# Layernorm shift products on GpSimd, low halves of q and k on VectorE, loops written out, in an adaLN transformer block

### What does this kernel compute?

```python
mod = (silu(c) @ wmod).reshape(8, 6, 1, 256)
sa, ca, ga, sb, cb, gb = (mod[:, i] for i in range(6))
ga, gb = (sign(g) * maximum(abs(g), 0.25) for g in (ga, gb))
h = layernorm(x) * (1 + ca) + sa
x = x + ga * attn(h)
h = layernorm(x) * (1 + cb) + sb
x = x + gb * ffn(h)

def attn(x):                                    # B, S, D, H = 8, 512, 256, 16
    pos_k, pos_q = split_heads(sin_cos_table(S, D) @ w_pos.T)
    xn = layernorm(x) * gamma + beta
    tok_k, tok_q, tok_v = split(xn @ w_tok.T)
    a = (tok_q @ tok_k.T + pos_q @ pos_k.T) / (1 / sqrt(2 * dh))
    a = softmax(a + bias_table[rel])            # per head, over the keys
    return a @ tok_v

def ffn(x):                                     # fp4_linear quantises both operands in blocks of 16
    return fp4_linear(silu(fp4_linear(x, w_gate)) * fp4_linear(x, w_up), w_down)
```

### What does the change do?

The low half of q and k of batches 1 to 7 is made by DVE with one instruction, psM times the scale minus the high half, after ACT's high half; ACT's copy to QF and POOL's subtraction are gone for those batches, and the bank is freed by DVE. The product of the negated mean and the reciprocal deviation (nm), two for each prepared batch, moves from one DVE instruction to two on POOL behind the power. The row of the high half of the maxima is stored by ACT's own DMA queue right behind its copy, instead of by SP after the low half. ACT evacuates the outputs before the middle heads' exponential instead of after it. The second centring is done in two parts, two tiles at the end of a window and two at the start of the next. SP issues the load of group 0 before the maxima of group 2. Five of the loops over windows, one on each engine, are written out.

```diff
--- before.py
+++ after.py
@@ -127,6 +127,7 @@
         ve = sb("ve", [P, QT])
         rs = sb("rs", [P, QT])
         nm = sb("nm", [P, QT])
+        neg = sb("neg", [P, QT])
         half = sb("half", [P, QT])
         eps = sb("eps", [P, 1])
         svec = sb("svec", [P, 1])
@@ -262,8 +263,8 @@
         pos_loaded = sem("pos_loaded")
 
         x_loaded, modl_loaded, xres_loaded, ga_loaded = (sem(f"{n}_loaded") for n in ("x", "modl", "xres", "ga"))
-        ln_nm, ln_st, ln_mv, ln_ve, ln_rs, ln_xhat, ln_mul, ln_mul_dve, ln_h, ln_xn = (sem(f"ln_{n}") for n in (
-            "nm", "st", "mv", "ve", "rs", "xhat", "mul", "mul_dve", "h", "xn"))
+        ln_neg, ln_nm, ln_st, ln_mv, ln_ve, ln_rs, ln_xhat, ln_mul, ln_mul_dve, ln_h, ln_xn = (sem(f"ln_{n}") for n in (
+            "neg", "nm", "st", "mv", "ve", "rs", "xhat", "mul", "mul_dve", "h", "xn"))
         misc_ready, misc_free = sem("misc_ready"), sem("misc_free")
         split_hi, split_lo = sem("split_hi"), sem("split_lo")
         pos_hi, pos_lo = sem("pos_hi"), sem("pos_lo")
@@ -353,7 +354,7 @@
 
             for j in range(QT):
                 step(0, j, lambda d: j + d >= 0)
-            with eng.Fori(1, B - 1) as i:
+            for i in range(1, B - 1):
                 for j in range(QT):
                     step(i, j, lambda d: True)
             for j in range(QT):
@@ -385,8 +386,12 @@
 
             eng.wait_ge(ln_xhat, QT * B)
             eng.wait_ge(misc_ready, misc(B - 2, "m1") + 1)
-            eng.wait_ge(split_lo, NG * B)
+            eng.wait_ge(misc_free, misc(B - 2, "p3") + 1)
             eng.wait_ge(ln_h, QT * B)
+
+        def m_row(g, low):
+            r = ROWS_S + low
+            return QS[r:r + 1, HG * g:HG * (g + 1), :].rearrange("p h (t n) -> p (h t) n", n=P)
 
         def split(b, g):
 
@@ -473,7 +478,10 @@
             def qk_out(b, g):
                 wait(sp, qk_loaded[g], 64 * b)
                 settled(sp)
-                sp.wait_ge(split_lo, split(b, g) + 1)
+                if b:
+                    sp.wait_ge(misc_free, misc(b - 1, f"p{g}") + 1)
+                else:
+                    sp.wait_ge(split_lo, g + 1)
                 settled(sp)
                 sp.dma_start(qk_d[g].rearrange("a s p n -> (s p) a n"), QHL[:, g % 2])\
                     .then_inc(split_stored[g % 2], 16)
@@ -511,9 +519,7 @@
 
 
                 sp.wait_ge(m_lo, b * NG + g + 1)
-                for r, t in ((ROWS_S, MH), (ROWS_S + 1, ML)):
-                    dst = QS[r:r + 1, HG * g:HG * (g + 1), :].rearrange("p h (t n) -> p (h t) n", n=P)
-                    sp.dma_start(dst, t[:, :]).then_inc(m_loaded, 16)
+                sp.dma_start(m_row(g, 1), ML[:, :]).then_inc(m_loaded, 16)
 
             for g in range(NG):
                 qk_in(0, g)
@@ -568,9 +574,9 @@
                 sp.dma_start(GA, mod_d[b, 2 * D:3 * D].partition_broadcast(P)).then_inc(ga_loaded, 16)
                 if not last:
                     qk_out(b + 1, 0)
+                    qk_in(b + 1, 0)
                 m_in(b, 2)
                 if not last:
-                    qk_in(b + 1, 0)
                     qk_out(b + 1, 1)
                     qk_in(b + 1, 1)
                 m_in(b, 3)
@@ -585,7 +591,7 @@
             sp.wait_ge(mods_stored, 32)
             sp.wait_ge(su_ready, 20)
             sp_window(0, True, True, False)
-            with sp.Fori(1, B - 2) as b:
+            for b in range(1, B - 2):
                 sp_window(b, False, True, False)
             sp_window(B - 2, False, False, False)
             preparation_done(sp)
@@ -651,8 +657,13 @@
                 nc.gpsimd.tensor_scalar(ve[:, :], mv[:, :, 1], EPS, None, ALU.add).then_inc(ln_ve, 1)
                 if centred:
                     pool.wait_ge(*centred)
+                    nc.gpsimd.tensor_scalar(neg[:, :], mv[:, :, 0], -1.0, None, ALU.mult).then_inc(ln_neg, 1)
                 pool.wait_ge(ln_ve, n + 1)
                 nc.gpsimd.tensor_tensor(rs[:, :], ve[:, :], half[:, :], ALU.pow).then_inc(ln_rs, 1)
+                if centred:
+                    pool.wait_ge(ln_neg, n - 3)
+                    pool.wait_ge(ln_rs, n + 1)
+                    nc.gpsimd.tensor_tensor(nm[:, :], neg[:, :], rs[:, :], ALU.mult).then_inc(ln_nm, 1)
 
             def modulate(b, t):
 
@@ -778,9 +789,6 @@
                 if u == 4 and not last:
                     for kc in range(KC):
                         x_low(kc, misc(b, f"xT{kc}"))
-                for what, k, g, idx in uses(b, u - 1, last):
-                    if what == "p":
-                        qk_low(k, g, idx)
                 if prep:
                     if u == 5:
                         rstd(2 * (b + 2), (ln_xn, QT * (b + 2)))
@@ -800,7 +808,7 @@
                 pool.wait_ge(h_loaded[g], 16)
             for u in range(4):
                 add_bias(0, u)
-            with pool.Fori(0, B - 2) as b:
+            for b in range(0, B - 2):
                 window(b, True)
             window(B - 2, False)
             def f_rstd(t):
@@ -960,8 +968,9 @@
                 else:
                     act.wait_ge(split_stored[g % 2], 16 * split_turn(b, g))
                 nc.scalar.activation(QHL[:, g % 2, 0], bank, ACT.Copy, scale=svec_down[:, 0:1]).then_inc(split_hi, 1)
-                wait(act, split_lo, split(b, g))
-                nc.scalar.activation(QF[:, :], bank, ACT.Copy, scale=svec_down[:, 0:1]).then_inc(misc_free, 1)
+                if bank is not psM:
+                    wait(act, split_lo, split(b, g))
+                    nc.scalar.activation(QF[:, :], bank, ACT.Copy, scale=svec_down[:, 0:1]).then_inc(misc_free, 1)
 
             def evac_v(b, n, idx, bank=psM):
                 act.wait_ge(misc_ready, idx + 1)
@@ -977,6 +986,10 @@
                 nc.scalar.activation(MH[:, :], psM[0:HG * QT, 0:P], ACT.Copy, scale=-1.0).then_inc(m_hi, 1)
                 wait(act, m_lo, k)
                 nc.scalar.activation(MF[:, :], psM[0:HG * QT, 0:P], ACT.Copy, scale=-1.0).then_inc(misc_free, 1)
+                act.wait_ge(m_hi, k + 1)
+                if b:
+                    act.wait_ge(st_outer[1], (b - 1) * UNITS + QT * (g + 1))
+                act.dma_start(m_row(g, 0), MH[:, :]).then_inc(m_loaded, 16)
 
             def take_values(b, t, idx):
 
@@ -1063,6 +1076,8 @@
 
             def attend(b, u, last, prep=False):
                 nb, v, n = unit(b, u)
+                if u == 2 and 0 < b < B - 1:
+                    centre_in(Xn, 2 * b - 1, ALL[2:4], ln_xn)
                 for o in range(2):
                     if bias_on_pe(v, o):
                         act.wait_ge(st_outer[o], n + 1)
@@ -1070,6 +1085,8 @@
                     else:
                         act.wait_ge(biased_outer[o], biases_on_dve(nb, v, o))
                         exp_biased(PT[:, v % 2, o, :], exp_outer[o])
+                    if o == 1 and u >= QT and u % QT == 0:
+                        evac_out(b, u // QT - 1)
                     if not last or not late(b, u + 1):
                         copy_middle(*unit(b, u + 1)[0:2], o + 1)
                 if late(nb, v):
@@ -1077,8 +1094,6 @@
                 else:
                     act.wait_ge(biased_pool, 2 * n + 2)
                 exp_biased(middle(v % QT), exp_pool)
-                if u >= QT and u % QT == 0:
-                    evac_out(b, u // QT - 1)
                 if not last and UNITS - 2 <= u:
                     t = u - UNITS + 2
                     take_values(b + 1, t, misc(b, f"v{t // 2}"))
@@ -1096,7 +1111,7 @@
                         act.wait_ge(misc_ready, misc(b, "xT1") + 1)
                     centre_in(X, 2 * b, ALL[2 * (u - 6):][:2], ln_xhat)
                 if prep and u == 17:
-                    centre_in(Xn, 2 * b + 1, ALL, ln_xn)
+                    centre_in(Xn, 2 * b + 1, ALL[0:2], ln_xn)
 
             ALL = range(QT)
 
@@ -1109,7 +1124,7 @@
                 copy_middle(0, 0, j)
             for u in range(2):
                 attend(0, u, False)
-            with act.Fori(0, B - 2) as b:
+            for b in range(0, B - 2):
                 window(b, True)
             window(B - 2, False)
             def f_evac_xT(t, s):
@@ -1223,6 +1238,7 @@
                 last.then_inc(ln_st, len(tiles))
 
             def aggregate(n):
+                wait(dve, ln_rs, n)
                 dve.wait_ge(ln_st, QT * (n + 1))
                 settled(dve)
                 for t in ALL:
@@ -1403,14 +1419,13 @@
                 nc.vector.tensor_tensor(dst, o[:, :, :, 0:DH], RL[:, :, :].unsqueeze(3).broadcast_to([P, QT, HG, DH]),
                                         ALU.mult).then_inc(misc_free, 1)
 
-            def shift_of(b, second, centred):
-
-                n = 2 * (b + 2) + second
-                dve.wait_ge(ln_rs, n + 1)
-                dve.wait_ge(*centred)
-                nc.vector.scalar_tensor_tensor(out=nm[:, :], in0=mv[:, :, 0], scalar=-1.0, in1=rs[:, :], op0=ALU.mult,
```

(19 more changed lines are left out.)

### What does the profiler show before the change?

How to read it: one execution, slowest core, us unless ns; L and a number is a source line. 1 busy time by engine, 2 the same in 40 slices (tenths; PEclk the granted TensorE clock), 3 DMA queues, 4 the chain that set the end, 5 groups by cost and what they waited for, 6 DMA issues and landing times. The chain is left out here.

```text
span 936.0 us, 18400 instructions
## 1 busy us (share of the span) xinstructions
PE 789.8 (84%) x4020; PEld 348.7 (37%) x4020; DVE 818.7 (87%) x2146; ACT 659.2 (70%) x1283; POOL 667.9 (71%) x689
## 2 busy tenths in 40 slices
PE   3545888889988988988988988987679999999996
PEld 1222222323323332332322323321245565556664
DVE  2799899989988988988988988998589999999983
ACT  3341699989998998998998898985544454444441
POOL 2357687988987987987987987682366666666662
PEclk9876899999999999999999999997999999999999
DMA  8886212122122132122122112120022212211210
GB/s 298 273 273 188 64 35 80 59 85 74 53 93 71 36 101 77 42 97 70 55 97 68 57 62 71 55 85 13 6 74 60 61 49 84 70 60 37 90 40 23
DMA packets 58235, 76.90 MB, mean 82 GB/s; under 512 B 8168, under 2 KB 48752, under 8 KB 58176
## 3 DMA queue, kind: packets, MB, share of 16 engines
q1 hardware_dynamic: 53120, 63.74, 22.3%
q10 hardware_dynamic: 5056, 12.59, 3.8%
HBM read 58.08 MB, written 17.97 MB: 81 GB/s over the span
## 5 line engine op out<-in xcount | busy, mean ns | idle before, releaser
L1354 DVE CUSTOM_DVE_ANT_0 PS<-PS,arena 128x512 f32<-128x512 f32 x512 | 342.7, 708 | 2.9 <-PE PS L1728 2.5
L1728 PE MATMUL PS<-KS,QS 112*128 112x512 f16 x512 | 198.0, 394 | 49.3 <-DMA KS<-qk_d 25.5
L1047 ACT ACTIVATE PT<-PT 128x512 f32<-128x512 f32 (+1 forms) x288 | 206.4, 719 | 11.0 <-DVE PT L1380 9.8
L1380 DVE TENSOR_TENSOR PT<-PS,arena 128x512 f32<-128x512 f32 x224 | 153.5, 687 | 45.4 <-PE PS L1765 32.7
L1765 PE MATMUL PS<-QS,KS 114*128 114x512 f16 x512 | 165.5, 386 | 22.4 <-ACT PM L1055 10.8
L697 POOL TENSOR_TENSOR PT<-PT,arena 128x512 f32<-128x512 f32 x120 | 151.8, 1273 | 23.6 <-ACT PT L1055 23.4
L1782 PE MATMUL PS<-PT,Vc 128*32 128x512 f32 x768 | 139.1, 615 | 23.7 <-ACT OT L1044 13.6
L697 POOL TENSOR_TENSOR PM<-PM,arena 128x512 f32<-128x512 f32 x120 | 150.5, 1271 | 9.1 <-ACT PM L1055 9.1
L1860 PE MATMUL PS<-WGU,Vn 128*128 128x512 f16 (+1 forms) x576 | 126.0, 365 | 5.2 <-DVE arena L1564 2.9
L1728 PEld LDWEIGHTS PS<-KS,QS 112*128 112x128 f16 x512 | 49.6, 97 | 204.1 <-DVE mx L1354 92.2
L1901 PE MATMUL PS<-WDN,arena 128*128 128x256 f32 (+1 forms) x384 | 100.7, 392 | 1.9 <-ACT arena L1157 1.9
(11 more groups left out here) (174 smaller groups left out, 1357.7 us busy)
## 6 DMA issues: line engine op xcount, KB each, us to landing
qk_d<-QHL SPq DMA_DIRECT2D x32, 256.0 KB, 2.1
QS<-qk_d SPq DMA_DIRECT2D x64, 128.0 KB, 2.7
KS<-qk_d SPq DMA_DIRECT2D x64, 128.0 KB, 2.7
arena<-rows_h ACTq DMA_DIRECT2D x4, 1792.0 KB, 11.6
X<-x SPq DMA_DIRECT2D x8, 512.0 KB, 3.6
MODL<-mod_d SPq DMA_DIRECT2D x16, 256.0 KB, 3.6
wraw<-x SPq DMA_DIRECT2D x8, 512.0 KB, 3.6
x_d<-wraw SPq DMA_DIRECT2D x8, 512.0 KB, 2.9
```

What stands on the lines that cost most here:

```text
L1047: nc.scalar.activation(p, p, ACT.Exp).then_inc(done, 1)
L1354: nc.vector.tensor_tensor_reduce(out=score_bank(N_S * g + t), in0=score_bank(N_S * g + t), in1=G[:, HG * g + t // QT, x0:x0 + S][:, ::-1], ...
L1380: nc.vector.tensor_tensor(PT[:, u % 2, o, :], psT[:, o, :], H32[:, HG * g + OUTER[o], y0:y0 + S][:, ::-1], ALU.add)\
L1728: nc.tensor.matmul(score_bank(N_S * g + t), QS[0:ROWS_S, h, P * qt:P * (qt + 1)], KS[0:ROWS_S, h, :], start=True, stop=True).then_inc(s_re ...
```

### How fast was the old version?

| | us |
|---|---|
| median of three runs | 943.49 (941.97 to 943.94) |
| the profiled execution: its own time | 938.07 |
| span of its trace | 936.0 |
| DVE busy over the span | 818.7 (87%) |
| PE busy | 789.8 (84%) |
| POOL busy | 667.9 (71%) |
| ACT busy | 659.2 (70%) |

### What was expected?

No single engine was taken as saturated by far in attention; DVE and ACT left 47 and 48 us idle. The sum 16.6 - 10 - 8 - 4, some 5.5 us off 943.5, gave 938 us, range 923 to 954.

### Did it help?

The edit saved 1.4% of the run time.

The changed kernel takes 929.07 us (median of 4 runs, 926.95 to 933.03) beside 943.72 us for the kernel before: 14.6 us less, ratio 0.9862 with a 95% interval of 0.9824 to 0.9901.

A forecast was written before the change was run, and what follows sets the result against it.

The forecast's parts named there:

- window-end step: Attention window ends: splitting the run of four centring activations on ACT and unrolling a loop branch gives 10 us back.
- step on the keys: TensorE's waits for reloaded keys: low half straight from PSUM and an earlier load give 8 us back.
- step on the early evacuation: DVE's 26.4 us of waits for transposed scores: earlier output evacuation and 19 us less on ACT take perhaps 4 us.
- charge to DVE: DVE in attention: 28 low halves add 20.8 us, 12 shift products leave with 4.2 us; 16.6 us gained, counted in full.
- The rival, 958 us: Attention: gaps stay, DVE's 16.6 us count in full, time near 958 us; chance of slower 0.33.

### Why was the prediction right, and where its sum was off?

The forecast was a small gain, 943.5 to 938 us. It came out as a gain, 14.6 us instead of 5.5. The direction was right, and its largest term, 10 us at the window ends, is near the 10.3 us that the loops alone took off; the cause named there was half wrong, and the sizes of the other steps were not confirmed. That they came out together on the right side is in part luck.

**The main cause of the gain is the writing out of the loops.** The kernel before with nothing changed but its six loops took 934.39 us, 10.3 us less than the 944.69 us beside it. In the trace of before, DVE stood for 2.2 to 2.7 us at each of five window ends with nothing in the profile that it waited for:

```profile
473.08 0.14 DVE L1354 DVE_READ_ACCUMULATOR2_ANT mx<- 128x1 f32 x1
475.66 0.69 DVE L1380 TENSOR_TENSOR PT<-PS,arena 128x512 f32<-128x512 f32 x1 [2.44 <-issue]
```

The trace has a fetch of instructions in this gap. Among the DMA queues of the stretch 473.22 to 475.66 us stands one packet of a queue called instruction:

```profile
q14 instruction: 1, 0.01, 0.8%
```

It starts at 473.60 us and moves 8 KB; DVE goes on 2.06 us later. Each of the five gaps holds one such packet, and DVE goes on 2.06 to 2.17 us after its start. In the changed kernel with its loops kept the five gaps are 1.45 to 1.67 us, and the time from packet to restart is 1.98 to 2.18 us there, as each packet starts 0.3 to 0.6 us before DVE has run out of work. With DVE's loop alone written out the gaps are gone, and this queue has 19 packets in 146 to 640 us instead of 34. So the fetch at the loop's end is the likely cause of the gap; that nothing else in those 2 us holds DVE is inferred from the ten like intervals. The Trainium skill, Runtime: NRT & Kernel Launch, section Instruction fetch mechanics, says that a taken branch to a target outside the instruction window forces a fetch of that page before the engine goes on. By that rule the trace agrees, with one packet in each gap.

The gap is more than its price. Written out on DVE alone, a window at full clock shrinks from 71.8 to 71.3 us and the kernel takes 938.44 us; DVE then waits 1.3 us longer for TensorE in it. Written out on all engines the window is 70.8 us, so the other engines' loops weigh about as much as DVE's; which of them, and by what, wasn't tested.

**The window-end step of the prediction: size near, cause half wrong.** It put 10 us there, for two things together, the branch and the run of four centring activations on ACT. With the loops written out alone that run was still whole, and the gap was gone and 10.3 us with it. With the centring put back into one run the changed kernel took 929.95 us, the same as with it split. So the gap belongs to the loop's end. The row above pointed there already: the releaser was called issue and not ACT.

**The step on the keys: right in direction, its 8 us not confirmed.** TensorE's 11.3 us of waits for reloaded keys are gone. With SP's old order of loads put back alone the kernel took 932.74 us, 3.7 us more (some 6 at the same mean clock, an estimate), with 0.8 us of that wait in each window, where it was about 2.0. With the low halves made by ACT and POOL again it took 938.79 us, 9.7 us more, but by another wait: in SP's new order the low row of the maxima queues behind loads that wait for the slower halves (10.6 us of waits of TensorE), and the granted clock fell to 0.63 for 3 us behind one of them. A part of those 9.7 us is the price of new order and old halves together, which never stood in the kernel before, so they don't size the step.

**The step on the early evacuation: right in direction.** With ACT's lighter load it got 4 us; put back alone it costs 6.8 us (935.88 us), 0.6 us in a window.

**The prices of pieces put back are prices in the changed kernel only.** With the low halves or the evacuation alone as before, the kernel is slower (938.79 and 935.88 us) than the kernel before with just its loops written out (934.39 us), which has none of these pieces. In windows at full clock it is the same with SP's order: 71.0, 71.4 and 71.6 us beside 70.8. So these pieces are tuned to one another, and their prices can't be added up into the gain.

**The charge to DVE, 16.6 us of new work counted in full, is the step that no run confirms.** DVE's busy time grew by 11.9 us over the span (818.7 to 830.6), although 28 low halves of 751 ns came and 12 shift products of 346 ns went, 16.9 us by their durations. The prediction also missed 18.0 us in which DVE stands before the low half waiting for ACT's high half:

```profile
DVE QHL L1426 <- ACT QHL L970: 18.0, 26, 1.5
```

Its idle time from 146 to 640 us still fell from 46.9 to 34.7 us, because the waits for transposed scores (26.4 to 8.5 us) and the loop ends (12.0 to 0) gave more than the new wait took. Whether the new work was a price is open. With the loops written out, all the rest of the change leaves a window at 70.8 us while DVE's busy time in it grows from 65.0 to 66.4 us, so it nets to nothing there. That fits a charge that vanished in DVE's idle time. It fits as well a charge of 1.4 us a window that was paid and made up for by SP's order (0.8 us a window when put back) and the evacuation (0.6 us), and TensorE did wait longer for DVE's maxima, 24.8 us instead of 12.2. The run that would tell, the low halves on DVE and nothing else changed in the kernel before, wasn't made.

**The parts don't add up.** Alone the loops give 10.3 us and the rest 7.3, together 14.6. At full clock a window takes 71.8 us before, 70.8 with the loops, 71.1 with the rest and 70.8 with both; the loops alone already reach it. The remaining 5.3 us between the medians with the loops alone and with all are not seen in attention: in the two traces, with two falls of the clock each, the last store of x1_d came at 673.04 us with the loops alone and at 674.76 with all. The difference stands behind it, in the feed-forward part, where both have the same number of instructions on every engine: 260.9 us at a mean granted clock of 0.97 beside 256.4 at 0.99. Over four runs each the mean clocks are 0.9595 and 0.9645, which by 0.56 us per 0.001 makes 2.8 us of the 5.3. The rest is open: those two kernels ran beside different runs of before, and the intervals of their ratios (0.9825 to 0.9942 and 0.9824 to 0.9901) overlap nearly wholly.

**The rival, 958 us, did not occur.** It needed DVE's load to count while the gaps stayed. With the loops back and everything else changed the kernel took 935.54 us, 7.3 us less than before; the gaps called issue came to 7.7 us instead of 12.0, as the fetch began before DVE had finished its work.

### What carries over to other kernels?

A gap whose releaser is called issue at the same place of every loop pass points at the loop itself: look for an instruction packet among the DMA queues of that gap, and write the loop out before reordering anything, and on every engine, as one engine's loop gave only half here. Don't take the gap's length for the gain: of 2.3 us a window, 1.1 came back with all loops written out. When work is moved to the busiest engine, place it where its input is already there: the 18.0 us before the low half were waits, not work. To price one piece of a change, try it alone on the kernel before too; put back alone in the changed kernel, three pieces each lengthened a window at full clock, by 0.2 to 0.8 us, though all of them together had not shortened it. An order of DMA issues is tuned to the speed of what each waits for; change one and look again at what stands behind it in the same queue.

### What did the runs show of the hardware?

At a loop's end DVE stood for 2.2 to 2.7 us, and for 1.5 to 1.7 us in the changed kernel with its loops kept; in both it went on about 2.1 us after a fetch of instructions had begun. The Trainium skill, Advanced Engine Details and Errata, section Control Flow Timing, gives about 51 ns for an unconditional branch. The measured gap of 2.44 us is some fifty times that, so the branch's own time isn't what a loop's end costs here.

A short stretch of little work on TensorE can be followed by a fall of its clock, and the same stretch can pass without one. In two windows of the changed kernel TensorE was busy 1.96 of 3 us, then 2.61 of 3, and the granted clock fell from 1.00 (2.4 GHz) to 0.74 and 0.69 (0.70 and 0.73 in the other window), so partly to the lower level of 1.2 GHz; these windows took 72.4 us instead of 70.8:

```profile
299.00:302.00 3.00, 1.96 (x15) 0.50 (x8) 3.00 (x9) 2.52 (x5) 1.27 (x1) 1.00 0.27 90
302.00:305.00 3.00, 2.61 (x12) 0.34 (x10) 3.00 (x9) 2.33 (x6) 2.28 (x3) 0.74 0.02 3
305.00:308.00 3.00, 3.00 (x19) 1.72 (x16) 2.28 (x7) 1.44 (x2) 2.78 (x4) 0.69 0.00 0
```

The window between those two has the same stretch at the same place, 1.96 and 2.62 us of 3, and kept its clock:

```profile
371.42:374.42 3.00, 1.96 (x14) 0.49 (x7) 3.00 (x9) 2.52 (x5) 1.27 (x1) 1.00 0.28 93
374.42:377.42 3.00, 2.62 (x15) 0.66 (x14) 3.00 (x9) 2.38 (x6) 2.22 (x3) 1.00 0.02 3
```

Over 35 runs of the kernel before, time and mean granted clock go together (0.949 with 950.71 us, 0.967 with 939.97 to 941.32); by the straight line the clock's spread stands for 10 of the 12 us that its runs spread, an estimate.
